# Attention and quantized feed-forward on 8 cores: row statistics emitted earlier, one PSUM eviction moved to ScalarE

## The diff under test

The statistics of the next tile (its x load, seven VectorE steps, Ln and Exp on ScalarE, the transposition on TensorE and the copy of the row) are emitted after the K projection of a tile instead of after its K-V products. The eviction of `pbtr` into `aq2T` is done by ScalarE (Copy activation) instead of VectorE, and those that wait for it wait for ScalarE's count.

```diff
         vK = emit_proj(pbA, XRT, wckT, ROW["wcks"], ROW["bfk"], t,
                        [("cDV", vXRT)] + pbA_free)
+        emit_next_tile_stats(t)
         vNM = dv(lambda e, s=s: e.reduce_max(
...
                 waits=[("cAC", vEK), ("cDV", vS2)] if pr == 0 else (),
                 inc=(pr == NPAIR - 1))
-
-        emit_next_tile_stats(t)
...
         last_vTA[0] = vTA
-        ev = dv(lambda e, s=s: e.tensor_copy(aq2T[:, s * D:(s + 1) * D],
-                                             pbtr[...]),
-                waits=[("cPE", vTA)])
+        ev = ac(lambda e, s=s: e.activation(
+            aq2T[:, s * D:(s + 1) * D], pbtr[...], ACTF.Copy,
+            bias=0.0, scale=1.0), waits=[("cPE", vTA)])
         nonlocal_tr["aqT_ev"] = ev
-        tr_free[:] = [("cDV", ev)]
+        tr_free[:] = [("cAC", ev)]
...
-                    waits=(([("cDV", aqT_ev)] + gb_free[ss])
+                    waits=(([("cAC", aqT_ev)] + gb_free[ss])
                            if c == 0 else []) + [wgld[c]],
```

More of the change, by code:

```diff
@@ L1013, in main_mm @@
             dbg_store("wuT0", wuT[:, 0:DI], [wuld[c] for c in range(CH)])
-            dbg_store("aqT0", aq2T[:, 0:D], [("cDV", aqT_ev)])
+            dbg_store("aqT0", aq2T[:, 0:D], [("cAC", aqT_ev)])
         for oc in range(CH):
```

## What the kernel has to compute

```python
x = x + attn(layernorm(x), Wq, bq, Wk, bk, Wv, bv, Wfq, bfq, Wfk, bfk)
x = x + ffn(layernorm(x), w_gate, w_up, w_down)

# attn: q and k are softmaxed over all 1024 features, then split into 16 heads
q = softmax((h @ Wq.T + bq) @ Wfq.T + bfq)
k = softmax((h @ Wk.T + bk) @ Wfk.T + bfk)
v = h @ Wv.T + bv
scores = q @ k.T                      # per head
ctx = (scores / scores.sum(-1)) @ v   # no softmax here: k.T @ v can be formed first

# ffn: weights rounded to {-1, 0, 1} * scale, activations to 8-bit levels per row
gate = silu(bitlinear(x, w_gate)); up = bitlinear(x, w_up)   # 1024 -> 4096
out = bitlinear(gate * up, w_down)                           # 4096 -> 1024
```

## Where the time went without the edit

| what | value |
|---|---|
| measured | 2131.49 us median of 3 (2094.49 to 2169.09) |
| profiled execution | 2097.16 us, span 2095.6 us |
| TensorE matmul busy | 1315.0 us (63%) |
| VectorE busy | 706.6 us (34%) |
| ScalarE busy | 683.0 us (33%) |
| GpSimd busy | 203.4 us (10%); 24 adds of 128x4096 of 7929 ns |
| granted TensorE clock | 0.82 on every core |
| load of an own x tile | 4.8 us from issue to landing (median) |
| sweep, a tile of the first 16 | K projections start at 322.5, 346.9, 371.5 us |
| sweep, a tile with GpSimd adds | signs start at 715.3, 743.0, 770.6 us |
| sweep, the last tiles | K projections start at 1035.3, 1055.5, 1075.8 us |
| feed-forward, first half | quantization passes start at 1253.9, 1291.8, 1330.3, 1368.5 us |

### Profiler output for the unedited kernel

How to read it: one execution, slowest core, us unless ns; L and a number is a source line. 1 busy time by engine, 2 the same in 40 slices (tenths; PEclk the granted TensorE clock), 3 DMA queues, 4 the chain that set the end, 5 groups by cost and what they waited for, 6 DMA issues and landing times.

```text
span 2095.6 us, 17600 instructions; the slowest of 8 cores (2079.5 to 2095.6 us)
## 1 busy us (share of the span) xinstructions
PE 1315.0 (63%) x5801; PEld 556.5 (27%) x5801; DVE 706.6 (34%) x1339; ACT 683.0 (33%) x641; POOL 203.4 (10%) x44
## 2 busy tenths in 40 slices
PE   0071666777766454444651478887878879149999
PEld 0020222222232121111220133333333334014444
DVE  0020233333344344444341154554545544000111
ACT  0000014444323665555001155555565564100000
POOL 0100000000003555556000000000000000000000
PEclk9996977777777666666775698999999999559999
DMA  8724025556543567775019712112112121666653
GB/s 107 96 40 80 17 100 191 191 196 207 205 154 112 207 244 257 260 261 184 28 35 186 165 46 82 55 46 91 46 49 87 46 66 31 135 103 154 161 158 114
DMA packets 309194, 261.32 MB, mean 125 GB/s; under 512 B 262704, under 2 KB 262832, under 8 KB 305840
## 3 DMA queue, kind: packets, MB, share of 16 engines
q10 hardware_dynamic: 144384, 132.13, 22.2%
q1 hardware_dynamic: 160224, 117.56, 18.3%
q0 software_dynamic: 4496, 10.50, 3.8%
HBM read 159.50 MB, written 69.21 MB: 109 GB/s over the span
## 4 chain that ended last, share of the span: by engine, by line
PE 42%; ACT 12%; DVE 12%; DMA 11%; ACTq 9%; DVEq 6%; issue 4%; SPq 4%; POOLq 0%
ACTq L68 8%; PE pbA L1027 8%; PE pbV L1036 7%; DVEq L68 6%; PE pbA L557 5%; PE pbV L1182 5%; PE pbA L1182 5%; PE pbV L557 3%; DMA wdT<-s_dq 3%; DMA wfqT<-s_wfq 3%; PE pbA L252 3%; ACT tq L1078 3%; ACT hqb L1082 2%; SPq L825 2%; ACT pwq L510 2%
## 5 line engine op out<-in xcount | busy, mean ns | idle before, releaser
L1027 PE MATMUL pbA<-wgT,aq2T 128*128 128x512 bf16 x1024 | 271.4, 412 | 130.1 <-ACT silu_b L1042 55.5
L1036 PE MATMUL pbV<-wuT,aq2T 128*128 128x512 bf16 x1024 | 254.3, 392 | 36.0 <-DMA wuT<-s_uq 36.0
L523 POOL TENSOR_TENSOR pwq<-ppb,pwq 128x4096 bf16<-128x4096 bf16 x24 | 189.8, 7929 | 541.0 <-ACT pwq L510 541.0
L1050 DVE SCALAR_TENSOR_TENSOR hmid<-pbV,smal,silu_b 128x512 f32<-128x512 f32 x128 | 96.1, 751 | 323.8 <-ACT silu_b L1042 206.6
L557 PE MATMUL pbA<-wckT,xrT 128*128 128x512 bf16 x512 | 179.5, 513 | 30.6 <-DVE xrT L622 30.6
L1027 PEld LDWEIGHTS pbA<-wgT,aq2T 128*128 128x128 bf16 x1024 | 103.0, 103 | 271.9 <-issue 172.3
L1182 PE MATMUL pbA<-wdT,hqT 128*128 128x512 bf16 x512 | 126.1, 398 | 72.8 <-DMA wdT<-s_dq 72.8
L1036 PEld LDWEIGHTS pbV<-wuT,aq2T 128*128 128x128 bf16 x1024 | 103.8, 101 | 172.0 <-issue 61.6
L1042 ACT ACTIVATE silu_b<-pbA,smal 128x512 f32<-128x512 f32 x128 | 88.0, 687 | 128.2 <-PE pbA L1027 78.3
L557 PE MATMUL pbV<-wvT,xrT 128*128 128x512 bf16 x512 | 121.6, 380 | 0.0
L1182 PE MATMUL pbV<-wdT,hqT 128*128 128x512 bf16 x512 | 111.8, 379 | 0.0
(11 more groups left out here) (132 smaller groups left out, 1324.2 us busy)
## 6 DMA issues: line engine op xcount, KB each, us to landing
pchunk<-wg ACTq DMA_DIRECT2D x16, 2048.0 KB, 12.3
pchunk<-wu ACTq DMA_DIRECT2D x16, 2048.0 KB, 12.9
pchunk<-wd ACTq DMA_DIRECT2D x16, 2048.0 KB, 12.6
xt_buf<-x_own SPq DMA_DIRECT2D x32, 512.0 KB, 4.8
s_hq<-hqb SPq DMA_DIRECT2D x16, 1024.0 KB, 6.6
xt_buf<-x_oth SPq DMA_DIRECT2D x16, 512.0 KB, 9.9
s_gq<-pwq SPq DMA_DIRECT2D x8, 1024.0 KB, 10.1
s_uq<-pwq SPq DMA_DIRECT2D x8, 1024.0 KB, 12.3
```

The lines of the kernel that those rows point to most:

```text
L523: vW = p.op("gpsimd", lambda e, SGP=SGP, PWQ=PWQ: e.tensor_tensor(PWQ, SGP, PWQ, op=ALU.add), [("cAC", prep2_ac[k])], "cGP", 1)
L1027: vG = pe(lambda e, c=c, oc=oc, gp=gp, s=s: e.matmul(gp[:, 0:512], aq2T[:, s * D + c * 128:s * D + (c + 1) * 128], wgT[:, c * DI + 512 * o ...
L1036: vU = pe(lambda e, c=c, oc=oc, up_=up_, s=s: e.matmul(up_[:, 0:512], aq2T[:, s * D + c * 128:s * D + (c + 1) * 128], wuT[:, c * DI + 512 ...
L1050: e.scalar_tensor_tensor(hmid[:, oc * 512:(oc + 1) * 512], up_[:, 0:512], smal[:, sm + 6:sm + 7], silu_b[:, ss * 512:(ss + 1) * 512], op0= ...
```

## Measured

New time over old: 1.0377, so slower.

The changed kernel takes 2176.28 us (median of 10 runs), the kernel before 2097.95 us in the same comparison. Ratio 1.0377, 95% interval 1.0362 to 1.0391: 79 us more.

A forecast was written before the change was run, and what follows sets the result against it. The prediction took the order of in-order engines to decide, with TensorE setting the feed-forward pace. From 2097 us it added 93 for feed-forward and took off 20 and 12 in the sweep: 2158 us, range 2120 to 2195.

The forecast's parts named there:

- Main cause: Feed-forward: ScalarE's eviction behind eight passes starts TensorE 9.7 us late, 3.5 returned; net 6.2 us, 15 tiles, +93 us.
- Last tiles of the sweep: Attention sweep, last four tiles: next tile's statistics move under the K projection, giving back some 4.9 us each, -20 us.
- Tiles with a Q projection: Attention sweep, 15 tiles: late x load delays V by 2 us and frees the Q maximum by as much: about 0.
- Tiles beside GpSimd's adds: Attention sweep, 12 tiles: ScalarE's next signs begin earlier, less the moved chain's wait for adds; 1 us gain each, -12 us.
- the way to 2067 us: Sweep chain slips between adds: 12 tiles gain 4 us, 15 others 2; feed-forward tiles lose 4.5; 2067 us; within 2% 0.20.

## Afterwards

### Why the prediction held, and which term of it was wrong

The forecast was 2158 us (2120 to 2195) and slower; the measured time is 2176 us. The kernel is slower by 79 us; the 15 feed-forward tiles lost 90 us, and the attention sweep gave 11 back.

**Main cause: right.** The kernel is slower because the eviction of the transposed activations (`aq2T`, the left operand of the next tile's gate and up matmuls) stands in ScalarE's order behind eight quantization passes. The argument was that TensorE would start the next tile's gate matmuls 9.7 us late, get 3.5 us back because a later stop vanishes, and so lose 6.2 us in each of 15 tiles, 93 us. In the traces it starts 10.72 us after the passes begin instead of 1.02 (9.7 us lost) and makes up 4.0 us until its fifth block of gate matmuls; the 15 tiles take 659.6 us instead of 569.8, 89.8 us or 6.0 a tile. With the eviction moved alone the kernel took 2185.6 us, 90 us more than before. With the same ScalarE eviction emitted ahead of the passes, and the statistics moved as well, it took 2092.7 us, as the kernel before: most of the loss is the order and not the engine. What the engine itself costs shows against the kernel with the statistics moved and VectorE's eviction (2080.9 us): 12 us in all, 0.6 us a tile (578.6 us for 15 tiles instead of 570.2).

**TensorE's clock: a small part.** Busy time by stretch, kernel before, core 3, 450 us of the feed-forward; columns: stretch, its length, busy us of PE, PEld, DVE, ACT and POOL with counts, granted clock, DMA share, GB/s.

```profile
1250.00:1700.00 450.00, 366.05 (x1687) 162.96 (x1686) 227.63 (x491) 254.97 (x296) 0.00 (x0) 0.93 0.21 64
```

The same view of the changed kernel, same core and stretch:

```profile
1250.00:1700.00 450.00, 323.86 (x1484) 144.46 (x1483) 192.88 (x419) 227.03 (x263) 0.00 (x0) 0.85 0.18 57
```

The mean falls from 0.93 to 0.85, but it counts the time in which TensorE stands too: on core 3 from 1285.0 to 1290.5, without a matmul, the granted clock was 0.50. A matmul costs 218 ns of busy time instead of 217 in these stretches (323.86 us for 1484, 366.05 us for 1687). In the tiles shown the changed kernel has one slow start (blocks of 3.57 us, at a granted clock of 0.50, and 2.99 us for eight matmuls, then 1.89 us at 1.00), and the kernel before had two (3.57 and 3.18, then 2.85 and 2.65 after its stop). Over all tiles, by the two pages, gate and up matmuls are busy for 531.0 us instead of 525.7: 5 us, which is part of the 90.

**Last tiles of the sweep: right.** I counted 4.9 us for each of four tiles, -20 us, since the statistics leave the path between one tile and the next. With the eviction left to VectorE and the statistics moved in all tiles but those beside GpSimd's adds, the last five intervals from one K maximum to the next took 83.9 us instead of 109.2: -25 us, 6.3 a tile.

**Tiles with a Q projection: a term too small.** I set it to 0, because the x tile's load seemed to come so late that V would wait for the statistics as long as the Q maximum came earlier. In a tile of the changed kernel (core 3) the load landed within 3.8 us of its issue (issued at 415.03, scan from 418.82) instead of the 4.8 I took, and V came right behind K. The Q maximum, which had stood behind the statistics on VectorE, started 0.5 us after the Q projection's last matmul did (432.23 to 432.72) instead of 2.9 us (435.78 to 438.63). The first 13 intervals shrank by 11.6 us in sum: the first grew by 4.3 us, since its load took 11.8 us there (core 3, issued at 291.67, scan from 303.44), and the other 12 shrank by 1.3 us each. With the statistics late only beside the adds, the whole stretch ahead of and between the first adds gave 19 us (321.6 to 307.8 and 372.6 to 367.5).

**Tiles beside GpSimd's adds: the term with the wrong sign.** I counted 1 us of gain in each of 12: ScalarE could begin its next signs (the passes that feed GpSimd's adds) earlier, less what waiting for the running add would cost the moved chain. The moved chain does wait for the adds, but it waits twice and ends only with the second: the square sum of 1.2 us took 7.9, a 128x1 product of 0.16 us took 7.43, and the row's transposition, and the V projection behind it, stood 14 us. So the way to 2067 us that I held against my forecast, in which the chain slips between the adds and these tiles gain 4 us each, fails here. ScalarE's next signs follow the exponential of K, which now stands behind that chain, so they did not begin earlier but later: 4.9 us after the adds end (738.62 to 743.56) instead of 4.2 (738.81 to 743.00). The pair of adds has itself become 1.0 us longer. Together this is the growth of a tile from 27.6 to 29.4 us, some 20 us in 11 intervals; a further 9 us are lost once, between the first pair of adds and the second (44.4 us instead of 35.6). That tile is the last with a Q projection: before, its V and Q projections ran beside the adds (V from 659.17, the adds until 671.80, core 7), now V stands until the adds are over (V from 666.86, the adds until 664.81) and Q comes behind it, and ScalarE's next signs follow the Q maximum (40.1 us after the signs before them instead of 31.3). With the statistics left late in these tiles alone the sweep took 759 us instead of 791 with all moved: the term is +32 us, not -12. By sum: 90 - 25 - 19 + 32 = +78, measured +79; predicted 93 - 20 + 0 - 12 = +61. The two misses, -19 and +44, partly cancelled, so it is in part luck that the total came within 18 us; the direction did not hang on it.

The Trainium skill, page "SBUF — State Buffer", section "SBUF: two separate sides", states that VectorE and GpSimd share a port pair that is an exclusive lock, held for a whole instruction, and that a VectorE operation with two SBUF inputs needs it against a GpSimd operation that reads SBUF. This trace agrees: the square sum (L338) and the 128x1 product (L345), which have two inputs in SBUF, took 7.9 and 7.4 us beside the adds and 1.2 and 0.16 without them, while the 128x1 operation between them (L341), which has one, took 0.15 us beside the second add. The number of inputs is not all of it: in the kernel before, a 128x8 cast with one input took 5.05 us and ended with the add. That the waits are this lock and nothing else was not tried by a run of its own.

### What to carry to other kernels

Before an eviction goes to another engine, look at what stands ahead of it in that engine's order, not at its busy share: ScalarE was busy a third of the span, and a copy of 1.0 us behind eight passes cost 6 us a tile; the same copy ahead of them cost 0.6 (15 tiles each). When work is emitted earlier to get it off one path, check what other engine it meets there: the same move gave 6 us a tile in the last tiles of the sweep, 1.3 us in most tiles with a Q projection, under which part of the chain had already run, and took 1.8 us or more where GpSimd added. A move may be right in one stretch of a loop and wrong in another, and can be made to depend on the tile: with the statistics late only beside the adds, and VectorE's eviction kept, the kernel took about 2052 us instead of 2095.

### What the runs showed that I had not expected

- The wait between VectorE and GpSimd goes both ways: the pair of adds took 16.80 us beside the moved statistics and 15.82 without them (8418 against 7930 ns an add), 1.0 us more, about the length of the 1.2 us square sum. That it runs between the two adds and holds the second up fits its end (722.94 + 7.92 = 730.86, about where the first add would be over and the square sum done), but is argued, not tried.
- With TensorE's next tile started early (ScalarE's copy ahead of the passes), the tile got no shorter: 38.6 us against 38.0. TensorE then stood 6.87 us at its third block for ScalarE. Going by these waits, ScalarE's passes and the two that follow set the tile in this stretch, and TensorE's start only matters when it falls behind them.
